# Feed-forward: each Gelu issued a tile ahead of the copy to its high half, with four result buffers

### What is the reference?

```python
x = x + _L0_attn_ref(_layernorm(x), ...)
x = x + _L0_ffn_ref(_layernorm(x), ...)
x = x + _L1_attn_ref(_layernorm(x), ...)
x = x + _L1_ffn_ref(_layernorm(x), ...)

def _L1_ffn_ref(x, w1, b1, w2, b2):
    h = jax.nn.gelu(jnp.einsum('bse,eh->bsh', x, w1) + b1, approximate=False)   # 128 -> 512
    return jnp.einsum('bsh,he->bse', h, w2) + b2                                # 512 -> 128
```

### What does the change do?

ScalarE issues the Gelu of tile j, and behind it the copy of tile j - 1; the copy of a chunk's last tile stands behind the first Gelu of the next chunk, and the very last copy alone at the end. `hidden` has four buffers in place of two, so the Gelu of a tile waits for the low half of the same tile a chunk earlier, in place of that of two tiles earlier. The engines other than ScalarE keep their order; VectorE only takes `hidden` by the new index.

```diff
-    hidden = sb("hidden5", [P, 2, 512], FP32)
+    hidden = sb("hidden5", [P, NF, 512], FP32)
...
+        def gelu(c, j):
+            act.wait_ge(up_full, at(c, NF, j + 1))
+            if c:
+                act.wait_ge(h_low, at(c - 1, NF, j + 1))
+            s.activation(hidden[:, j, :], ups[j][:, :], ACT.Gelu, bias=b1[:, j:j + 1],
+                         scale=1.0 / QS).then_inc(hidden_ready, 1)
+
+        def high_h(c, n, j):
+            if c >= 2:
+                act.wait_ge(y_full, c - 1)
+            act.wait_ge(hidden_ready, at(c, NF, j + 1))
+            s.activation(h[:, n, 0, j, :], hidden[:, j, :], ACT.Copy, scale=HIDDEN_S).then_inc(h_high, 1)
+
         def body(c, n):
             for j in range(NF):
-                act.wait_ge(up_full, at(c, NF, j + 1))
-                if not (fixed(c) and c == 0 and j < 2):
-                    act.wait_ge(h_low, at(c, NF, j - 1))
-                s.activation(hidden[:, j % 2, :], ups[j][:, :], ACT.Gelu, bias=b1[:, j:j + 1],
-                             scale=1.0 / QS).then_inc(hidden_ready, 1)
-                if not (fixed(c) and c < 2):
-                    act.wait_ge(y_full, at(c - 1, 1, 0))
-                act.wait_ge(hidden_ready, at(c, NF, j + 1))
-                s.activation(h[:, n, 0, j, :], hidden[:, j % 2, :], ACT.Copy, scale=HIDDEN_S).then_inc(h_high, 1)
-                if j == 1 and not (fixed(c) and c == N5 - 1):
+                gelu(c, j)
+                if j:
+                    high_h(c, n, j - 1)
+                elif c:
+                    high_h(c - 1, 1 - n, NF - 1)
+                if j == 1 and c < N5 - 1:
                     high_x(c + 1, 1 - n)
 
         steps(body)
+        high_h(N5 - 1, 1, NF - 1)
...
-                d.scalar_tensor_tensor(h[:, n, 1, j, :], hidden[:, j % 2, :], HIDDEN_S, h[:, n, 0, j, :],
+                d.scalar_tensor_tensor(h[:, n, 1, j, :], hidden[:, j, :], HIDDEN_S, h[:, n, 0, j, :],
```

### What did one profiled run look like?

How to read it: one execution, slowest core, us unless ns; L and a number is a source line. 1 busy time by engine, 2 the same in 40 slices (tenths; PEclk the granted TensorE clock), 3 DMA queues, 4 the chain that set the end, 5 groups by cost and what they waited for, 6 DMA issues and landing times. The chain is left out here.

```text
span 1107.4 us, 25286 instructions
## 1 busy us (share of the span) xinstructions
PE 934.8 (84%) x9152; PEld 701.2 (63%) x9152; DVE 823.1 (74%) x1905; ACT 682.9 (62%) x1320; POOL 495.2 (45%) x610
## 2 busy tenths in 40 slices
PE   4888999999999899995158998892499999999787
PEld 3577899888888888984035665562145555555455
DVE  4676688888888878776147767773589888987396
ACT  3576667676666666751046666662167777777586
POOL 4353444655555564654511010013777677750142
PEclk9799999999999999997579999997569999999999
DMA  8242233222222122201232332111111111110012
GB/s 188 53 106 53 72 80 80 55 53 55 55 48 58 41 60 48 63 12 45 60 91 81 118 104 76 53 30 38 52 50 54 48 50 48 46 42 18 1 22 56
DMA packets 104613, 65.39 MB, mean 59 GB/s; under 512 B 17715, under 2 KB 100116, under 8 KB 104496
## 3 DMA queue, kind: packets, MB, share of 16 engines
q1 hardware_dynamic: 88128, 45.46, 16.6%
q0 software_dynamic: 5760, 13.02, 4.1%
q10 hardware_dynamic: 10608, 5.37, 1.7%
HBM read 29.43 MB, written 18.87 MB: 44 GB/s over the span
## 5 line engine op out<-in xcount | busy, mean ns | idle before, releaser
L425 POOL TENSOR_TENSOR prob_l<-prob,prob_h 128x512 f16<-128x512 f32 x128 | 148.1, 1157 | 209.3 <-ACT prob_h L501 168.1
L1634 ACT ACTIVATE prob<-bank 128x512 f32<-128x512 f32 x256 | 148.4, 610 | 54.6 <-PE bank L1838 54.6
L1723 DVE TENSOR_REDUCE stat<-bank 128x2 f32<-128x512 f32 x256 | 164.1, 684 | 15.7 <-PE bank L1848 13.7
L498 ACT ACTIVATE prob<-bank,mask 128x512 f32<-128x512 f32 x128 | 88.1, 688 | 82.9 <-PE bank L896 79.5
L941 PE MATMUL bank<-u_out,o 128*128 128x128 f32 x1024 | 135.7, 276 | 0.0
L632 DVE TENSOR_TENSOR q<-bank,q 128x512 f16<-128x512 f32 x128 | 87.8, 688 | 60.7 <-ACT q L489 60.6
L941 PEld LDWEIGHTS bank<-u_out,o 128*128 128x128 f32 x1024 | 124.2, 192 | 1.3
L896 PE MATMUL bank<-q,xk 128*128 128x256 f16 x768 | 105.5, 274 | 5.6 <-DMA q<-m_neg 5.6
L1133 POOL DMA_DIRECT2D expert_out<-y x24 | 17.9, 745 | 180.2 <-ACT y L1200 180.2
L1266 DVE TENSOR_TENSOR hidden<-bank,gate 128x512 f32<-128x512 f32 (+1 forms) x96 | 56.3, 600 | 55.3 <-ACT gate L1183 55.1
L666 DVE TENSOR_TENSOR o<-bank,num 128x512 f32<-128x512 f32 x128 | 87.5, 683 | 8.7 <-PE bank L926 8.0
(11 more groups left out here) (231 smaller groups left out, 2522.9 us busy)
## 6 DMA issues: line engine op xcount, KB each, us to landing
comb<-xs SPq DMA_DIRECT2D x128, 64.0 KB, 2.1
comb<-rows SPq DMA_DIRECT2D x128, 64.0 KB, 2.3
slots<-zeros ACTq DMA_DIRECT2D x5, 1024.0 KB, 6.0
x_raw<-slots SPq DMA_DIRECT2D x7, 640.0 KB, 5.3
w_raw<-in_w SPq DMA_DIRECT2D x8, 512.0 KB, 3.5
expert_out<-y POOLq DMA_DIRECT2D x16, 256.0 KB, 3.3
rows<-xs SPq DMA_DIRECT2D x64, 32.0 KB
w_raw<-in_w SPq DMA_DIRECT2D x32, 64.0 KB, 3.4
```

The lines of the kernel that those rows point to most:

```text
L425: g.tensor_tensor(prob_l[:, u % 2, :], prob[:, u % 2, :], prob_h[:, u % 2, :], ALU.subtract).then_inc(low_ready, 1)
L498: s.activation(prob[:, u % 2, :], scores[u % 2][:, :], ACT.Exp, bias=mask[:, u:u + 1], scale=SM0)
L1634: s.activation(prob[:, h % (2 * PG1), :], scores[n % 3][:, :], ACT.Exp, scale=SM1).then_inc(prob_ready, 1)
L1723: d.tensor_reduce(stat[:, j % 2, h % PG1, h // PG1, :], bank_of("max", j, h)[:, :].rearrange("p (t k) -> p t k", t=2), AX.X, ALU.max).then ...
```

### How long did it take before?

| | us |
|---|---|
| median of 3 runs | 1113.38 |
| profiled execution, its own time | 1109.05 |
| its span | 1107.4 |
| busy in the span: TensorE / VectorE / ScalarE / GpSimd | 934.8 / 823.1 / 682.9 / 495.2 |
| the same from 1052.00 to 1107.40, where most of the feed-forward lies | 45.42 / 45.15 / 42.22 / 17.23 |

### What did the forecast say?

The prediction took a ring through TensorE, ScalarE and VectorE to bound each feed-forward chunk. Its terms, 3.4 + 1.4 + 0.5 = 5.3 us, taken as 5.0, gave 1118.4 us, range 1114.8 to 1120.8.

### Did it help?

The edit cost 0.61% of the run time.

The changed kernel takes 1116.69 us (median of 22 runs, 1112.74 to 1125.14) where the one before takes 1111.37 us (22 runs, 1105.80 to 1119.29). The two medians lie 5.3 us apart. The ratio of the two kernels' runs is 1.0061, with a 95% interval of 1.0044 to 1.0078, which is about 6.8 us. The profiled execution has a span of 1115.8 us, against 1107.4.

What follows compares the result with a forecast made beforehand.

Steps and rivals of the forecast that it cites:

- a loop through three engines: Feed-forward stage: a ring through three engines, not ScalarE alone, sets a chunk's time; the late fourth copy closes it.
- The loop's length: Steady chunks: 4.81 us of TensorE, then Gelu, fourth copy, low half and hand-overs, 6.84 us in place of 6.16.
- TensorE's transposes and up tile 1: TensorE, while the fourth low half is under way: about 1.25 us of work, covering only part of the 2.0 us.
- The five periods from chunk 2 to chunk 7: First Gelus of chunks 2 to 7: 5 x (6.84 - 6.16) = 3.4 us lost.
- The last chunk: Down starts about 7.45 us after the first Gelu, where it was about 6.08: 1.4 us more.
- The late start: First chunks: the first low half comes some 0.5 us later, and the first chunks with it.
- What hides in slack: Early stalls of VectorE can hide some of the delay: 5.0 us taken in place of the sum of 5.3.
- The saving that was bought: ScalarE: each copy's wait for the Gelu just before it goes, but the saved time buys nothing inside the ring.

### Why was the prediction right?

The prediction was 1118.4 us with a range of 1114.8 to 1120.8; the changed kernel took 1116.69 us, 1.0061 times the one before. That is a loss of 6.8 us by the ratio (1.0044 to 1.0078) and of 5.3 us between the medians of 22 runs each, where 5.0 were forecast. The forecast was added to 1113.38 us, the median of three runs of the kernel before, which is 2.0 us above the median of 22.

**Main cause: the fourth copy of each chunk behind the first Gelu of the next.** That Gelu waits for TensorE's up product, TensorE's down product waits for the fourth low half, and so each steady chunk became a loop through three engines: the first Gelus lie 6.96 us apart where they lay 6.16 us apart before, and TensorE waits 0.94 us for the low half in each. With four buffers and this copy alone moved, all others right behind their Gelus, the kernel took 1.0061 times the time of before (1.0037 to 1.0085), the full loss, with periods of 6.82 us. With the four buffers alone it took 1.0011 (0.9984 to 1.0039). With the changed order on ScalarE kept and TensorE given its third up tile ahead of the first down tile, so that it has 0.65 us more to do meanwhile, its wait shrank from 0.94 to 0.29 us, the mean period from 6.96 to 6.52 and the stage by 3.6 us in one trace. Ten runs of that kernel did not get faster (1.0060, 1.0033 to 1.0086), and why is open.

**The loop's length** was forecast as 6.84 us: 4.81 of TensorE, then Gelu, copy and low half with their hand-overs, 2.03. The kernel with only the fourth copy late measured 6.81 to 6.82 us. TensorE's transposes and up tile 1 covered 1.09 of the 2.03 us, where the forecast had about 1.25; that figure was not in the sum. The change has 6.96, for a step that the forecast left out: the second copy is late too, so the low half of the next x ends only at 1072.46, and up tile 0 begins at 1072.52, 0.14 us after the down matmuls would have made way for it (the last began at 1072.33, and they follow each other by 0.05 to 0.06). The five periods from chunk 2 to chunk 7 gave 4.04 us, against 3.4 forecast; that is the mis-sized term.

**The last chunk** was forecast 1.4 us longer from its first Gelu to its down product; it measured 7.42 against 6.08, 1.34 longer. **The late start** was forecast as 0.5 us; the first low half began 1.92 us after the first Gelu in place of 1.39, and chunk 0 took 0.53 longer. The stage as a whole took 62.81 us in place of 56.70, so 6.1 where the forecast's terms summed to 5.3.

**What hides in slack.** The forecast took 0.3 us off because early stalls of VectorE would absorb some of the delay. They did not: chunk 1 took 0.15 us more, not less.

**What the forecast had wrong about the kernel before.** It said that a loop through three engines sets the time of a chunk, before the change as well. From 1064.88 to 1083.54, most of chunks 2 to 5, the chain of waits lies on VectorE alone. From 1078 to 1084 VectorE was busy for 5.93 of 6.00 us and TensorE for 5.86, and chunks 4 and 5 took 6.02 us each, so both were nearly full. The sum was not hurt, since it used the measured 6.16 us.

**What it did not see.** It had one loop; the moved copies close several. With the fourth copy back in its place and the first three still a Gelu late, the kernel still took 1.0048 times the time of before (1.0024 to 1.0072). There the first copy waits for the second Gelu, VectorE stands still for 0.41 us, GpSimd's add begins in that gap, and VectorE's low half takes 1.59 us in place of 0.69: periods of 7.42 us. With the add made to wait until that low half is done, the periods were 6.52 to 6.61 us and the ratio 1.0024 (1.0004 to 1.0044). With only the second and third copy late, the periods were 6.46 us while VectorE still has normalisation to do, through the third copy behind the fourth Gelu, and the ratio 1.0013 (0.9984 to 1.0042). The late fourth copy itself closes a second loop of 6.64 us, over VectorE's result, moments and low half of the next x; it set the pace once TensorE had its third up tile to do first. The losses do not add up: the first three copies late cost nearly as much (1.0048) as all four (1.0061). The loops run side by side and the longest sets the pace; in the changed kernel the fourth copy's wait in the chain keeps VectorE's result late, and the first low half follows it at once (1075.22 and 1075.82).

**The saving that was bought.** A copy right behind its Gelu starts 0.78 us after it, a copy behind another tile's Gelu 0.57 to 0.59 us after that (1095.37 and 1095.94). This is real, about 0.2 us for each of 32 pairs, and ScalarE's idle time took it all: ScalarE now waits for TensorE 0.92 and 0.73 us in each steady chunk (13.0 us in the stage, against 1.1 before). ScalarE did not set the pace of the steady chunks.

### What carries over to other kernels?

Running one operation ahead on an engine shortens that engine's own chain but delays the operation it jumped. Ask what waits for the delayed one, and follow that until it comes back to the operation that jumped: if the way leads back, add it up as a period and compare it with the busy time of the fullest engine. Do this at the seam between chunks above all, and do it for each operation that moved, as several such loops run side by side and bringing back the worst alone leaves the next. Where two engines are nearly full, look also at what starts in a gap that you open.

### What did the runs show of the hardware?

- A low half on VectorE (`scalar_tensor_tensor`, a float32 and a float16 input of 128x512, both in SBUF) that started 0.23 us behind GpSimd's add (1.27 us, also from SBUF) took 1.59 us in place of 0.69. In the changed kernel VectorE was first, and there the add took 1.55 us and the low half 0.68, as its timelines of VectorE and GpSimd show:

```profile
1075.82 0.68 DVE L2101 SCALAR_TENSOR_TENSOR h<-hidden,h 128x512 f16<-128x512 f32 x1
...
1076.08 1.55 POOL L2034 TENSOR_TENSOR x_b<-X,b 128x512 f32<-128x512 f32 x1 [4.05 <-DVE y L2095]
```

The Trainium skill, page "SBUF — State Buffer", section "Who interferes with whom", says that a VectorE instruction with two SBUF inputs contends with a GpSimd instruction that reads SBUF, and that the order of issue decides who blocks. The traces agree, with the numbers above: whoever came second paid, 0.90 or 0.28 us. The kernel before had such a meeting too, in chunk 2:

```profile
1064.85 1.27 POOL L2034 TENSOR_TENSOR x_b<-X,b 128x512 f32<-128x512 f32 x1 [2.83 <-DVE y L2085]
1064.88 1.78 DVE L2091 SCALAR_TENSOR_TENSOR h<-hidden,h 128x512 f16<-128x512 f32 x1 [0.21 <-ACT h L2069]
```

That chunk took 6.73 us. In the changed kernel the result and the first low half follow each other without a gap in every steady chunk, and VectorE comes first: its gaps lie elsewhere.
- Two ScalarE operations that don't depend on each other overlap: the Gelu is 0.69 us long, and the copy behind it starts after 0.59. The Trainium skill, page "ScalarE: Activation LUTs", section "What ACT_TABLE_LOAD costs", has back-to-back ACTIVATEs overlap by about 93 ns; the trace agrees.
- TensorE's granted clock fell to 0.50 (1.2 GHz) at different places of the first chunks in the traces, each of another kernel. In that of the kernel with the add moved it was low for some 7 us; an estimate of what it cost is 2.3 to 2.9 us, as chunk 1 took 9.49 us where it took 7.15 in the kernel before and the later chunks of its own took 6.6. Single executions of one kernel lie up to 13.5 us apart (1105.80 to 1119.29 before), more than any two of these kernels differ. The periods of the steady chunks, all at full clock, tell the loops apart where total times do not; each is from one trace, and in one case, the third up tile moved on TensorE, the runs did not follow them.
